# The gated delta loop of a 16-stage kernel: block rows loaded one pass earlier, and the level masks multiplied by VectorE

## The chip, the core and the metric

The kernel runs on one core of a Trainium2 chip. The metric is the device time of one execution in microseconds (us). Three runs of the kernel before gave 2592.07, 2596.14 and 2597.77 us; the median is 2596.14 us.

## The reference

The kernel computes a chain of 16 stages (attention forms, state space layers, feed-forward layers) on 8 sequences of 256 tokens with 128 features, all in float32. The change lies in one of them, the gated delta stage. Its recurrence, for 4 heads with keys of 32 and values of 64 numbers, is in the reference a scan over tokens:

```
S = S * exp(g_t)
kv = einsum('bhk,bhkv->bhv', k_t, S)
delta = (v_t - kv) * b_t
S = S + k_t[..., :, None] * delta[..., None, :]
o = einsum('bhk,bhkv->bhv', q_t, S)
```

## The kernel before

The stage `gated_delta_stage` (L1471) does not scan. It cuts each sequence b (0 to 7) into two chunks u of 128 tokens. For each chunk and head there is a triangular 128 x 128 matrix N (tile `nt`, in `ln_xc` or `ln_sq`), made of key products and decays, and the kernel needs the inverse X of the identity plus N, and its transpose. It builds it in two parts.

First the 16 x 16 blocks on the diagonal. There are 64 of them for a sequence, and they are laid one to a partition. SyncE's queue (SP) does the move through DRAM: `to_blocks(b)` stores N whole (`delta_u`, 512 KB) and loads the blocks (`delta_ub`, 64 KB); VectorE's `substitute(b, first, end)` (L2112) computes 15 rows of the inverse, each with one TENSOR_TENSOR (L2122) and one TENSOR_REDUCE (L2126) of 1 to 225 elements on 64 partitions, and copies the transpose (L2130), which raises `w_done`; `from_blocks(b)` stores the result and its transpose into diagonal places (`delta_x`, twice 64 KB), waits, and loads them back whole (`x16`, in tile `delta_xi`, twice 512 KB). The working tile `delta_w` is single, so row 0 of substitution b+1 also waits for the stores of b (`w_stored`). `delta_ub` has two halves.

Then three levels (lv = 4, 5, 6) double the block size from 16 to 128. A level takes, for each u: a masked copy of N in `bm` (L1991, GpSimd, 128 x 512 elements, both inputs in SBUF); `first_product` (L1712, TensorE); a copy out of PSUM (L1900, ScalarE); `second_product` (L1722, and L1726 but for the last level); and `subtract` on VectorE (L2140 and L2145). `bm` has two buffers, so a mask waits for the first product two levels back.

The loop over b runs in the order that is written out by hand for each engine. One lap takes the levels of b, the substitution of b+1 in pieces between subtracts (rows 0-3, 4-7, 8-11, 12-14), the decay terms, masks and products of b+2 (`decay_sums`, `products`, `masked_products` L2109), and the state and output work of b-1 (`delta_first` L1733 and what follows). TensorE's `delta_first(b-1)` waits until `masked_products(b+2)` has freed its PSUM banks. GpSimd also makes the decay terms (L1976) and the causal mask (L1983) of b+2. SyncE runs everything in one line: to_blocks(0), from_blocks(0), to_blocks(1), then for each b from_blocks(b), to_blocks(b+1). The start of lap b is called T(b) below: the start of `first_product(b, 4, 0)`, the first L1712 with `delta_xi`.

Of the kernel before, what the change touches and what calls it, by code (L numbers as in the profile page):

```python
# [17 lines left out]
ALU = mybir.AluOpType  # L18
# [4 lines left out]
SEQS = 8  # L23
# [1447 lines left out]
def gated_delta_stage(K):  # L1471
# [8 lines left out]
    nc = K.nc  # L1480
# [4 lines left out]
    FIRST, BS, AHEAD = 4, 16, 2  # L1485
    NL = LEVELS - FIRST
    st = Stage(nc, "delta")
# [35 lines left out]
    level_mask = {lv: ct[:, toks(2 + lv - FIRST, P)] for lv in range(FIRST, LEVELS)}  # L1523
# [20 lines left out]
    nt = lambda b: nts[(b % 4) // 2][:, b % 2]  # L1544
# [22 lines left out]
    with nc.Block() as block:  # L1567
        @block.sync
        def _(sp):
            sp.dma_start(wt[:, :], K.d["delta_w"]).then_inc(st.w_ready, 16)  # L1570
            sp.dma_start(ct[:, :], K.d["delta_c"]).then_inc(st.c_ready, 16)
            sp.wait_ge(st.zeroed, 1)
            for i in range(4):
                sp.dma_start(full(dram_x[i, :]), gam[:, :, :, :].rearrange("p u h n -> p (u h) n")).then_inc(st.z_stored, 16)

            def to_blocks(b):
                sp.wait_ge(st.nt_done, 2 * b + 2)
                if b >= 2:
                    sp.wait_ge(st.u_loaded, 16 * (b - 1))
                sp.dma_start(full(dram_u[b % 2, :]), nt(b).rearrange("p u h n -> p (u h) n")).then_inc(st.u_stored, 16)  # L1580
                sp.wait_ge(st.u_stored, 16 * (b + 1))
                if b >= 2:
                    sp.wait_ge(st.w_done, b - 1)
                sp.dma_start(ub[:, b % 2], blocks(dram_u[b % 2, :])).then_inc(st.u_loaded, 16)

            def from_blocks(b):
                sp.wait_ge(st.w_done, b + 1)
                if b == 0:
                    sp.wait_ge(st.z_stored, 64)
                if b >= 2:  # L1590
                    sp.wait_ge(x_loaded[b % 2], 32 * (b // 2))
                    sp.wait_ge(st.xt_new, 2 * NL * (b - 2) + 2)
                    sp.wait_ge(st.x_new, 2 * (NL - 1) * (b - 2) + 2)
                for i in range(2):
                    sp.dma_start(blocks(dram_x[2 * (b % 2) + i, :]), w16[:, i]).then_inc(st.w_stored, 16)
                sp.wait_ge(st.w_stored, 32 * (b + 1))
                for i in range(2):
                    sp.dma_start(x16[i][:, b % 2].rearrange("p u h n -> p (u h) n"), full(dram_x[2 * (b % 2) + i, :]))\
                        .then_inc(x_loaded[b % 2], 16)

            to_blocks(0)
            from_blocks(0)
            to_blocks(1)
            for b in range(1, SEQS):
                from_blocks(b)
                if b + 1 < SEQS:
                    to_blocks(b + 1)

        @block.tensor
        def _(pe):  # L1610
# [349 lines left out]
        @block.gpsimd  # L1960
        def _(pool):
            for i in range(2):
                p = nc.gpsimd.memset(xi[i][:, :, 0:PAD], 0.0)
            p.then_inc(st.edge, 1)
            nc.gpsimd.memset(gam[:, :, :, :], 0.0).then_inc(st.zeroed, 1)
            pool.wait_ge(st.c_ready, 16)
            pool.wait_ge(st.conved, 4)
            for i in range(2):
                p = nc.gpsimd.memset(xi[i][:, :, :], 0.0)
            pool.wait_ge(st.g_done, 1)  # L1970

            def decay_terms(b):
                for u in range(2):
                    if b >= 1:
                        pool.wait_ge(st.lg_ready, 2 * (b - 1) + u + 1)
                    nc.gpsimd.tensor_tensor(gl[:, u], heads(after),  # L1976
                                            g[:, H * (2 * b + u):H * (2 * b + u + 1)].unsqueeze(2).to_broadcast([P, H, P]),
                                            ALU.mult).then_inc(st.gl_done, 1)

            def causal(b):  # L1980
                for u in range(2):
                    pool.wait_ge(st.gam_exp, 2 * b + u + 1)
                    nc.gpsimd.tensor_tensor(gam[:, u], gam[:, u], heads(upto), ALU.mult).then_inc(st.gam_masked, 1)  # L1983

            def level(b, lv):
                n = NL * b + lv - FIRST
                for u in range(2):
                    pool.wait_ge(st.nt_done, 2 * b + u + 1)
                    if n >= 2:
                        pool.wait_ge(st.y_ready, 2 * (n - 2) + u + 1)  # L1990
                    nc.gpsimd.tensor_tensor(bm[:, n % 2, u], nt(b)[:, u], heads(level_mask[lv]), ALU.mult)\  # L1991
                        .then_inc(st.bm_done, 1)

            for b in range(AHEAD):
                decay_terms(b)
                causal(b)
            level(0, 4)
            for b in range(SEQS):
                level(b, 5)
                if b + AHEAD < SEQS:  # L2000
                    decay_terms(b + AHEAD)
                    causal(b + AHEAD)
                level(b, 6)
                if b + 1 < SEQS:
                    level(b + 1, 4)

        @block.vector
        def _(dve):
# [123 lines left out]
            def subtract(b, lv, u):  # L2132
# [9 lines left out]
                if lv < LEVELS - 1:  # L2142
                    if lv > FIRST:
                        dve.wait_ge(st.x_new, 2 * ((NL - 1) * b + lv - FIRST - 1) + u + 1)
                    nc.vector.tensor_tensor(xm[:, u], x16[1][:, b % 2, u] if lv == FIRST else xm[:, u],  # L2145
                                            bank4(K.ps[:, 2 * u + 1, :]), ALU.subtract).then_inc(st.x_new, 1)

            def new_state(b):
                dve.wait_ge(st.s_ready, b + 1)
                nc.vector.tensor_tensor(state[:, :], K.ps[:, 5, 0:H * VD], s_mask, ALU.mult).then_inc(st.s_done, 1)  # L2150
# [11 lines left out]
            dve.wait_ge(st.gb_ready, NJ)  # L2162
            masked_products(0)
            masked_products(1)
            substitute(0, 0, BS - 1)
            for b in range(SEQS + 1):
                now, ahead, last, sub = b < SEQS, b + AHEAD < SEQS, b >= 1, b + 1 < SEQS
                if now:
                    if sub:
                        substitute(b + 1, 0, 4)  # L2170
                    subtract(b, 4, 0)
                    if sub:
                        substitute(b + 1, 4, 8)
                    subtract(b, 4, 1)
                    if sub:
                        substitute(b + 1, 8, 12)
                if ahead:
                    masked_products(b + AHEAD)
                if now:
                    if sub:  # L2180
                        substitute(b + 1, 12, 15)
                    subtract(b, 5, 0)
                    subtract(b, 5, 1)
                if last:
                    new_state(b - 1)
                    residual(b - 1)
                if now:
                    subtract(b, 6, 0)
                    subtract(b, 6, 1)
            for c in range(CC):  # L2190
                for j in range(NJ):
                    dve.wait_ge(st.on_rstd, at(c, j))
# [1825 lines left out]
```

## Time and profile before

| | |
|---|---|
| median of three runs | 2596.14 us |
| profiled execution, its own time | 2595.97 us |
| its span | 2594.2 us |
| PE busy / DVE busy / ACT busy / POOL busy | 2178.6 / 1745.1 / 1437.3 / 718.5 us |
| mean granted TensorE clock | 0.922 of full |
| the stage's loop, T(0) to T(7) | 1328.70 to 1543.66 us |

PE is TensorE, DVE VectorE, ACT ScalarE, POOL GpSimd, SP SyncE. The span lies between the first and the last instruction; the profiled execution's own time is 1.8 us longer and lies within the three runs. Times of the stage are given from the start of the span. A busy share over the whole span says little here, since the 16 stages have different limits, so the rows come from the stretch of the loop.

### The profile page before, as it was taken

The page shows a single profiled execution, that of the slowest core. Times are in us where ns is not written, and L with a number is a line of the kernel's source. Part 1 is how long each engine was busy: PE and PEld are TensorE (multiplying, and loading weights), DVE is VectorE, ACT ScalarE, POOL GpSimd, SP SyncE. Part 2 cuts the span into 40 slices and gives each one's busy share as a digit, 9 for nine tenths or more (in the row PEclk, how much of TensorE's full clock was granted, in tenths as well). Part 3 has the DMA queues.
Part 4 walks back from the last instruction along what each step waited for, and adds up shares of the span by engine and source line. Part 5 has one row for each costly group of instructions (what it writes and reads, how often), then busy time and mean ns, then how long its engine had stood idle before and what let it go on. Part 6 is the DMA issues. An engine that isn't in the chain of part 4 may idle for free. (4 is left out here: it accounts for less than half of the span.)

```text
span 2594.2 us, 43133 instructions
## 1 busy us (share of the span) xinstructions
PE 2178.6 (84%) x15292; PEld 1484.0 (57%) x15292; DVE 1745.1 (67%) x4383; ACT 1437.3 (55%) x3696; POOL 718.5 (28%) x472
## 2 busy tenths in 40 slices
PE   5999988999986999986447887777776989889998
PEld 4878865665543656553347773433423767665657
DVE  6777758878846888765556663356465989646874
ACT  3555546787754877766311116564544767235762
POOL 0000005554502645430133330000010879133000
PEclk9999998999998999999668898888986989887998
DMA  1000011011102011101022220000001222100010
GB/s 58 14 14 19 9 61 31 20 32 23 25 6 78 22 26 26 26 13 50 1 64 56 56 47 1 12 12 3 7 13 33 82 74 74 68 12 1 2 68 18
DMA packets 79492, 81.47 MB, mean 31 GB/s; under 512 B 28688, under 2 KB 64272, under 8 KB 78256
## 3 DMA queue, kind: packets, MB, share of 16 engines
q1 hardware_dynamic: 79280, 78.72, 10.6%
q8 instruction: 124, 2.03, 0.3%
q14 instruction: 88, 0.72, 0.1%
HBM read 53.94 MB, written 8.52 MB: 24 GB/s over the span
## 5 line engine op out<-in xcount | busy, mean ns | idle before, releaser
L1142 POOL TENSOR_TENSOR window_s<-window_s,window_soft 128x512 f32<-128x512 f32 x128 | 133.1, 1041 | 301.1 <-DVE window_soft L1172 301.1
L1232 DVE CUSTOM_DVE_ANT_0 window_s<-ps,window_mask,window_nrn 128x128 f32<-128x128 f32 x512 | 148.6, 346 | 95.7 <-PE ps L900 52.3
L1063 ACT ACTIVATE window_s<-window_s,window_soft 128x128 f32<-128x128 f32 x512 | 197.8, 394 | 2.5 <-DVE window_soft L1232 2.5
L3177 DVE TENSOR_TENSOR_SCAN mamba_bx<-ps,mamba_ab 128x256 f32<-128x256 f32 x256 | 154.6, 667 | 20.2 <-PE ps L2963 20.2
L1150 POOL TENSOR_TENSOR window_pa<-window_pa,window_pb 128x1024 f32<-128x1024 f32 x64 | 151.3, 2364 | 39.3 <-DVE window_pb L1214 39.3
L833 PE MATMUL ps<-window_wa,window_sh 128*128 128x512 f32 x256 | 128.8, 628 | 26.3 <-DVE window_pb L1214 14.6
L3347 ACT ACTIVATE rope_p<-ps,rope_mx 128x128 f32<-128x128 f32 (+1 forms) x256 | 104.3, 419 | 52.9 <-DVE rope_mx L3401 52.9
L2960 PE MATMUL ps<-mamba_m,mamba_xt 128*128 128x129 f32 x512 | 102.9, 283 | 29.8 <-ACT mamba_m L3035 20.6
L1073 ACT ACTIVATE window_pt<-ps 128x512 f32<-128x512 f32 x128 | 69.7, 595 | 85.6 <-PE ps L911 85.5
L3065 POOL TENSOR_TENSOR h<-mamba_bx,mamba_cbr 128x1024 f32<-128x1024 f32 x32 | 89.3, 2796 | 96.6 <-DVE mamba_bx L3177 96.1
L580 POOL TENSOR_TENSOR linattn_y<-linattn_y,linattn_wa 128x512 f32<-128x512 f32 x24 | 28.3, 1180 | 302.5 <-DVE linattn_xn L619 302.5
L3035 ACT ACTIVATE mamba_m<-mamba_step,mamba_b_tm 128x129 f32<-128x129 f32 (+1 forms) x256 | 78.4, 389 | 60.7 <-PE ps L2963 57.1
L83 PE MATMUL ps<-x,consts 128*128 128x512 f32 x120 | 72.3, 759 | 45.7 <-PEq L53 40.1
L2960 PEld LDWEIGHTS ps<-mamba_m,mamba_xt 128*128 128x128 f32 x512 | 82.1, 196 | 49.5 <-issue 49.5
L2963 PE MATMUL ps<-mamba_m,mamba_xt 128*128 128x128 f32 x512 | 100.8, 278 | 0.0
L1063 ACT ACTIVATION_READ_ACCUMULATOR window_s<-window_s,window_soft 128x1 f32 x512 | 99.6, 195 | 0.0
L417 PE MATMUL ps<-linattn_h,linattn_wb 128*128 128x512 f32 x192 | 95.9, 604 | 1.8 <-ACT linattn_h L493 1.8
L3053 POOL MEMSET mamba_xi<- 128x48 f32 x1 | 0.1, 148 | 350.3 <-POOLq L53 350.3
L3065 POOL TENSOR_TENSOR ln_xc<-mamba_bx,mamba_cbr 128x1024 f32<-128x1024 f32 x32 | 90.0, 2813 | 22.0 <-DVE mamba_bx L3177 21.5
L1900 ACT ACTIVATE delta_ym<-ps 128x512 f32<-128x512 f32 x48 | 28.7, 597 | 119.0 <-PE ps L1712 119.0
L426 PE MATMUL ps<-linattn_wb,linattn_hid 128*128 128x128 f32 x768 | 89.7, 275 | 0.0
L426 PEld LDWEIGHTS ps<-linattn_wb,linattn_hid 128*128 128x128 f32 x768 | 87.7, 192 | 0.0
(614 smaller groups left out, 6201.3 us busy)
## 6 DMA issues: line engine op xcount, KB each, us to landing
mamba_cbr<-mamba_c SPq DMA_DIRECT2D x32, 512.0 KB, 3.6
window_vs<-window_vt SPq DMA_DIRECT2D x64, 128.0 KB, 2.3
delta_xi<-delta_x SPq DMA_DIRECT2D x16, 512.0 KB, 4.7
switch_w<-in_switch_w SPq DMA_DIRECT2D x4, 2048.0 KB, 10.1
window_wa<-in_window_wa SPq DMA_DIRECT2D x4, 1152.0 KB, 6.7
linattn_wb<-in_linattn_wb SPq DMA_DIRECT2D x6, 513.0 KB, 3.5
window_wb<-in_window_wb SPq DMA_DIRECT2D x4, 537.5 KB, 7.8
window_sh<-y SPq DMA_DIRECT2D x16, 128.0 KB, 3.7
```

The source lines that it names most:

```text
L417: nc.tensor.matmul(K.ps[:, B_H + c % 2, :], w1(s, c), h[:, 1, s % 2, :], start=True, stop=True)\
L426: mm = nc.tensor.matmul(K.ps[:, B_O, toks(t, P)], hid[:, s % 2, c, toks(t, P)], w2(s, c), start=(c == 0), stop=(c == CH - 1))
L833: mm = nc.tensor.matmul(K.ps[:, B_Q + a, :], sh[:, tok(k)], w_qkv(l, a), start=True, stop=True)
L1063: a = nc.scalar.activation(s[:, k % 2, e, c, :], s[:, k % 2, e, c, :], ACT.Exp, scale=-1.0, bias=soft[:, k % 2, e, 1, c:c + 1], accum_out= ...
L1142: nc.gpsimd.tensor_tensor(s[:, k % 2, e], s[:, k % 2, e], soft[:, k % 2, e, 3, :].unsqueeze(2).to_broadcast([P, QC, P]), ALU.mult)\
L1150: nc.gpsimd.tensor_tensor(own, own, pb[:, :, :, :].rearrange("p a h d -> p (a h d)"), ALU.add)\
L1232: v = nc.vector.tensor_tensor_reduce(s[:, k % 2, e, c, :], K.ps[:, B_S + e, toks(c, P)], mask[:, k % 2, :], nrn[:, k % 4, h:h + 1], 3e38, ...
L2960: nc.tensor.matmul(out[:, at0:at0 + P + 1], xt[:, TH * H + 2 * q, toks(c, P)], m[:, (k // CC) % 2, 2 * q, :], start=(q % 2 == 0), stop=Fal ...
L2963: mm = nc.tensor.matmul(out[:, at0 + P:at0 + LEN], xt[:, TH * H + 2 * q + 1, toks(c, P)], m[:, (k // CC) % 2, 2 * q + 1, 0:P], start=False ...
L3065: nc.gpsimd.tensor_tensor(cg_buf(k), g_buf(k), cbr[:, (k // CC) % 4, :], ALU.mult).then_inc(st.cg_ready, 1)
L3177: g = nc.vector.tensor_tensor_scan(g_buf(k)[:, LEN * q:LEN * (q + 1)], K.ps[:, v_bank(k) + q // 2, at0:at0 + LEN], a_buf(k)[:, LEN * q:LEN ...
L3347: a = nc.scalar.activation(p[:, n % 2, e, part_of(t)], K.ps[:, 2 * (n % 2) + e, part_of(t)], ACT.Exp, bias=mx[:, n % 4, t, e:e + 1], accum ...
```

## The change

SyncE's two functions become four, and their order changes: the store and load of the blocks of b+1 stand ahead of the store and load of the result of b. The wait of the second launch (`xt_new`, `x_new`) moves from the store to the load. The level masks leave GpSimd for VectorE, with the same waits; GpSimd keeps decay terms and causal masks. VectorE's pieces of the substitution become rows 0-6, 7-8, 9, 10-12, 13-14.

```diff
-            to_blocks(0)
-            from_blocks(0)
-            to_blocks(1)
+            store_u(0)
+            load_u(0)
+            store_u(1)
+            load_u(1)
+            store_w(0)
+            load_x(0)
             for b in range(1, SEQS):
-                from_blocks(b)
                 if b + 1 < SEQS:
-                    to_blocks(b + 1)
+                    store_u(b + 1)
+                    load_u(b + 1)
+                store_w(b)
+                load_x(b)
...
-            for b in range(AHEAD):
+            for b in range(SEQS):
                 decay_terms(b)
                 causal(b)
-            level(0, 4)
-            for b in range(SEQS):
-                level(b, 5)
-                if b + AHEAD < SEQS:
-                    decay_terms(b + AHEAD)
-                    causal(b + AHEAD)
-                level(b, 6)
-                if b + 1 < SEQS:
-                    level(b + 1, 4)
...
+            def level(b, lv):
+                n = NL * b + lv - FIRST
+                for u in range(2):
+                    dve.wait_ge(st.nt_done, 2 * b + u + 1)
+                    if n >= 2:
+                        dve.wait_ge(st.y_ready, 2 * (n - 2) + u + 1)
+                    nc.vector.tensor_tensor(bm[:, n % 2, u], nt(b)[:, u], heads(level_mask[lv]), ALU.mult)\
+                        .then_inc(st.bm_done, 1)
...
             masked_products(1)
+            level(0, 4)
             substitute(0, 0, BS - 1)
             for b in range(SEQS + 1):
                 now, ahead, last, sub = b < SEQS, b + AHEAD < SEQS, b >= 1, b + 1 < SEQS
                 if now:
+                    level(b, 5)
                     if sub:
-                        substitute(b + 1, 0, 4)
+                        substitute(b + 1, 0, 7)
                     subtract(b, 4, 0)
                     if sub:
-                        substitute(b + 1, 4, 8)
+                        substitute(b + 1, 7, 9)
                     subtract(b, 4, 1)
                     if sub:
-                        substitute(b + 1, 8, 12)
+                        substitute(b + 1, 9, 10)
                 if ahead:
                     masked_products(b + AHEAD)
                 if now:
+                    level(b, 6)
                     if sub:
-                        substitute(b + 1, 12, 15)
+                        substitute(b + 1, 10, 13)
                     subtract(b, 5, 0)
+                    if sub:
+                        substitute(b + 1, 13, 15)
                     subtract(b, 5, 1)
                 if last:
                     new_state(b - 1)
...
                     subtract(b, 6, 0)
                     subtract(b, 6, 1)
+                    if sub:
+                        level(b + 1, 4)
```

## Rows read from the trace of the kernel before

**Rows 1.** Busy time by engine between lap starts: stretch, length, engines, clock, DMA share, GB/s.

```profile
1328.70:1358.87 30.17, 22.16 (x177) 21.43 (x177) 19.61 (x45) 4.78 (x8) 12.18 (x10) 0.83 0.25 58
...
1392.20:1423.41 31.21, 25.42 (x218) 23.72 (x216) 19.65 (x48) 6.32 (x12) 12.27 (x10) 0.89 0.24 56
...
1519.15:1543.66 24.51, 20.21 (x171) 18.48 (x169) 17.84 (x44) 5.50 (x11) 7.58 (x6) 1.00 0.24 52
```

**Rows 2.** Timeline of SyncE's queue: start, length, instruction.

```profile
1319.38 1.34 SPq L1595 DMA_DIRECT2D delta_x<-delta_w  x2
...
1379.92 1.30 SPq L1595 DMA_DIRECT2D delta_x<-delta_w  x2
...
1384.31 1.06 SPq L1580 DMA_DIRECT2D delta_u<-ln_sq  x1
1390.38 0.60 SPq L1584 DMA_DIRECT2D delta_ub<-delta_u  x1
...
1534.46 1.30 SPq L1595 DMA_DIRECT2D delta_x<-delta_w  x2
```

**Rows 3.** Timeline of VectorE, substitution of b = 0, before the loop.

```profile
1307.89 0.41 DVE L2122 TENSOR_TENSOR delta_tmp<-delta_w,delta_ub 64x1 f32<-64x1 f32 x1
...
1311.77 0.19 DVE L2122 TENSOR_TENSOR delta_tmp<-delta_w,delta_ub 64x25 f32<-64x25 f32 x1
...
1313.14 0.25 DVE L2122 TENSOR_TENSOR delta_tmp<-delta_w,delta_ub 64x64 f32<-64x64 f32 x1
...
1314.88 0.34 DVE L2122 TENSOR_TENSOR delta_tmp<-delta_w,delta_ub 64x121 f32<-64x121 f32 x1
...
1317.12 0.47 DVE L2122 TENSOR_TENSOR delta_tmp<-delta_w,delta_ub 64x196 f32<-64x196 f32 x1
```

**Rows 4.** Timeline of VectorE, first subtract of lap b = 0, then lap b = 2.

```profile
1336.06 0.69 DVE L2140 TENSOR_TENSOR delta_xt<-delta_xi,ps 128x512 f32<-128x512 f32 x1 [0.24 <-PE ps L1726]
...
1393.05 0.15 DVE L2122 TENSOR_TENSOR delta_tmp<-delta_w,delta_ub 64x1 f32<-64x1 f32 x1 [1.43 <-DMA delta_ub<-delta_u]
...
1394.38 0.16 DVE L2126 TENSOR_REDUCE delta_w<-delta_tmp 64x4 f32<-64x16 f32 x1
1397.94 0.69 DVE L2140 TENSOR_TENSOR delta_xt<-delta_xi,ps 128x512 f32<-128x512 f32 x1 [3.40 <-PE ps L1726]
...
1411.19 0.37 DVE L2130 COPY delta_w<-delta_w 64x256 f32<-64x256 f32 x1
```

**Rows 5.** Timeline of GpSimd, at the end of lap b = 2 and in lap b = 3.

```profile
1420.89 2.04 POOL L1976 TENSOR_TENSOR delta_gl<-delta_ct,delta_sm 128x512 f32<-128x512 f32 x2
1426.18 2.50 POOL L1983 TENSOR_TENSOR delta_gam<-delta_gam,delta_ct 128x512 f32<-128x512 f32 x2 [3.25 <-ACT delta_gam L1895]
```

**Rows 6.** Timeline of VectorE beside the last row of Rows 5.

```profile
1427.67 1.02 DVE L2122 TENSOR_TENSOR delta_tmp<-delta_w,delta_ub 64x4 f32<-64x4 f32 x1
```

**Rows 7.** Timeline of TensorE, lap starts and the first work behind the masked products.

```profile
1328.70 2.05 PE L1712 MATMUL ps<-delta_xi,delta_bm 128*128 128x128 f32 x8 [23.27 <-DMA delta_xi<-delta_x]
...
1408.73 1.94 PE L1733 MATMUL ps<-delta_v_tm,delta_xt 128*128 128x64 f32 x8 [4.61 <-DVE delta_pt L2109]
...
1413.98 1.11 PE L1722 MATMUL ps<-delta_xt,delta_ym 128*128 128x128 f32 x8
...
1529.22 1.00 PE L1733 MATMUL ps<-delta_v_tm,delta_xt 128*128 128x64 f32 x8
...
1531.90 1.06 PE L1722 MATMUL ps<-delta_xt,delta_ym 128*128 128x128 f32 x8
...
1543.66 2.02 PE L1712 MATMUL ps<-delta_xi,delta_bm 128*128 128x128 f32 x16 [0.80 <-issue]
```

**Rows 8.** Granted clock behind the wait of 4.61 us: stretch, engines, clock, DMA.

```profile
1407.40:1414.00 6.60, 5.27 (x25) 5.30 (x26) 3.96 (x9) 0.38 (x1) 0.00 (x0) 0.50 0.14 15
```

**Rows 9.** One line each on VectorE and GpSimd: ns min/median/max, both inputs in SBUF.

```profile
L2207 DVE TENSOR_TENSOR x<-x,y x4: 683/684/685, 1604.1 to 1605.9; 128x512 f32<-128x512 f32 x4
L1991 POOL TENSOR_TENSOR delta_bm<-ln_sq,delta_ct x24: 1263/1272/1416, 1369.8 to 1546.2; 128x512 f32<-128x512 f32 x24
```

More of the change, by code:

```diff
@@ L1574, in _, with store_u @@
                 sp.dma_start(full(dram_x[i, :]), gam[:, :, :, :].rearrange("p u h n -> p (u h) n")).then_inc(st.z_stored, 16)
-            def to_blocks(b):
+            def store_u(b):
                 sp.wait_ge(st.nt_done, 2 * b + 2)
@@ L1580, in to_blocks, with load_u @@
                 sp.dma_start(full(dram_u[b % 2, :]), nt(b).rearrange("p u h n -> p (u h) n")).then_inc(st.u_stored, 16)
+            def load_u(b):
                 sp.wait_ge(st.u_stored, 16 * (b + 1))
@@ L1584, in to_blocks, with store_w @@
                 sp.dma_start(ub[:, b % 2], blocks(dram_u[b % 2, :])).then_inc(st.u_loaded, 16)
-            def from_blocks(b):
+            def store_w(b):
                 sp.wait_ge(st.w_done, b + 1)
@@ L1591, in from_blocks, with load_x @@
                     sp.wait_ge(x_loaded[b % 2], 32 * (b // 2))
+                for i in range(2):
+                    sp.dma_start(blocks(dram_x[2 * (b % 2) + i, :]), w16[:, i]).then_inc(st.w_stored, 16)
+            def load_x(b):
+                if b >= 2:
                     sp.wait_ge(st.xt_new, 2 * NL * (b - 2) + 2)
                     sp.wait_ge(st.x_new, 2 * (NL - 1) * (b - 2) + 2)
-                for i in range(2):
-                    sp.dma_start(blocks(dram_x[2 * (b % 2) + i, :]), w16[:, i]).then_inc(st.w_stored, 16)
                 sp.wait_ge(st.w_stored, 32 * (b + 1))
@@ L1983, in causal @@
                     nc.gpsimd.tensor_tensor(gam[:, u], gam[:, u], heads(upto), ALU.mult).then_inc(st.gam_masked, 1)
[L1985 to L1992, printed above, removed]
-            for b in range(AHEAD):
+            for b in range(SEQS):
                 decay_terms(b)
                 causal(b)
-            level(0, 4)
-            for b in range(SEQS):
-                level(b, 5)
-                if b + AHEAD < SEQS:
-                    decay_terms(b + AHEAD)
-                    causal(b + AHEAD)
-                level(b, 6)
-                if b + 1 < SEQS:
-                    level(b + 1, 4)
         @block.vector
```

## Prediction

> **What bounds the kernel now.** I read the busy time between lap starts first. A lap from T(1) to T(6) takes 31 to 33.3 us (160.3 us for five), of which TensorE is busy 25 and VectorE under 22 [rows 1]: neither is full, so a chain of waits sets the lap. The timeline of SyncE's queue is next. The stores of a finished substitution go out at 1379.92, the block store of the next sequence only at 1384.31 and the block load at 1390.38 [rows 2]; the next substitution starts at 1393.05, behind a DMA [rows 4], 13.1 us after the last one ended. Third, VectorE's timeline. Four rows are done by 1394.54. Then it waits 3.40 us for the subtract, which TensorE allows at 1397.94, 5.74 us after T(2) = 1392.20, and from there to the end of the substitution at 1411.56 it works without a gap, 13.6 us [rows 4]. Eleven rows of substitution and the masked products lie in this stretch, and TensorE's `delta_first` starts at 1408.73, behind the masked products and 4.61 us of nothing [rows 7]. From there to T(3) = 1423.41 are 14.7 us. So a lap is 5.7 + 10.8 + 14.7: TensorE's way to the first subtract, VectorE's way to the masked products, TensorE's way to the next lap. Result rows land in good time: T(3) is 11.8 us behind the end of the substitution.
>
> How long they need is seen where TensorE waited for them: 1319.38 to T(0) = 1328.70, and 1534.46 to T(7) = 1543.66, that is 9.3 and 9.2 us from the store's issue to the first product [rows 2, 7]. In the second no block store was behind them in the queue; it is no faster for it.
>
> **The price of each part.**
>
> Blocks ahead: their store needs only the masked products, one lap earlier. Store to load is 6.1 us, load to first row 2.7 [rows 2, 4]. The start of a substitution is then free of DMA, and its rows 0 to 6 can lie before the first subtract. Nothing in VectorE's 3.4 us gap stops them.
>
> Rows: free of GpSimd, rows 0-3 take 1.5 us (1393.05 to 1394.54 [rows 4]), rows 4-6 1.37, rows 7-9 1.74, rows 10-12 2.24, rows 13-14 and the copy 2.26 up to the store's issue [rows 2, 3]: 9.1 together.
>
> Masks: six a lap on VectorE. The trace has none of this kind there; the nearest row is an add of two SBUF tiles of the same 128 x 512, four in 1604.1 to 1605.9, so 0.60 us each from start to start [rows 9]. The other end is GpSimd's own 1.27 us [rows 9]. I take 0.60, as it is the engine and the shape; 3.6 us a lap, against 3.7 us of GpSimd time in twos that leave it. Those of levels 4 and 5 stand before the first subtract, where VectorE is idle; level 6 (1.2 us) stands behind the masked products, on the path.
>
> GpSimd beside VectorE: a 64x4 multiply took 1.02 us while GpSimd worked [rows 5, 6], and rows like it 0.15 when it did not [rows 4]. In a lap GpSimd will start its causal masks 2.77 us after T, as now (1426.18 less 1423.41), run 2.50, then the decay terms, 2.04 [rows 5]: busy from T+2.8 to T+7.3. The SBUF — State Buffer page of the Trainium skill, "Who interferes with whom", says that a VectorE instruction with two SBUF inputs contends with a GpSimd one that reads SBUF, and that the later one is blocked until the first ends. The trace agrees (1.02 against 0.15), and by this rule the new masks, which have two SBUF inputs, could be held too.
>
> The lap, from T: the first subtract at T+5.74. It and the next three like it are pairs of 0.60, so 1.2 each. Subtract to 6.94; row 7 held until 7.31 by GpSimd, rows 7 and 8 to 8.4; subtract to 9.6; row 9 (0.63) to 10.25; four masked products (2.4) to 12.65; level 6 to 13.85; rows 10-12 to 16.1; subtract to 17.3; rows 13-14 and copy to 19.5. TensorE: `delta_first` at 12.8, and at full clock it and the first second_product take 2.68 us (1529.22 to 1531.90 [rows 7]), to 15.5, in time for the subtract at 16.1. So the substitution ends at T+19.5. Its result needs 9.2 us more: **28.7 us**. Without that wait the lap would be shorter: from the start of the other second_product (1413.98) to T(3) were 9.43 us [rows 7]; 15.5 + 9.43 is 24.9, and the subtract of that product comes 1.9 later than it did beside it, since rows 13-14 stand in front: 26.8. So **the result load becomes the bound**, by 1.9 us a lap. Those 1.9 us let VectorE run ahead: masks of levels 4 and 5 (2.4 us) and rows 0-6 (2.9) start some 2.6 us before T and end near T+2.7, just as GpSimd begins. If they did not, each row would be held up to 1.0 us, and the next lap would start later behind the same load, with the slack back.
>
> SyncE: the block store goes out at T+12.05 (the third masked product), lands by 18.15, its load is issued by 18.75, and the result's store stands behind it, at 19.5. A margin of 0.75 us, so I charge nothing; were a block store 1 us slower, 0.3 us a lap.
>
> Before the loop: the substitution of b = 0 took 1307.89 to 1319.38, 11.5 us [rows 2, 3]; now two masks (1.2) and 9.1 without GpSimd's masks beside it: T(0) 1.15 us earlier. Lap 0: TensorE comes back at half clock after 23 us of waiting, and the first subtract was 7.36 us after T(0) [rows 4, 7]; 28.7 + 1.6 = 30.3, against 30.17: +0.15. Lap 1: lap 0 has no work of a former sequence, so TensorE waits some 5 us for T(1), and I take the same 30.3, against 33.33: -3.0. Laps 2 to 5: 4 x 28.7 = 114.8 against T(6) - T(2) = 126.95 [rows 1]: -12.15. Lap 6 has no products of b+2: first subtract at T+4.0, the end at T+15.0, 24.2 against 24.51: -0.3. Lap 7 has no substitution, and its level 6 masks end before TensorE asks for the subtract: 0. Sum: -1.15 + 0.15 - 3.0 - 12.15 - 0.3 = **-16.45 us**. The profiled run's own 2595.97 less this is 2579.5; it lies 0.17 from the median, so 2580.
>
> **Rivals.**
>
> A, the clock falls as before. Behind the wait of 4.61 us the granted clock was 0.50 for 6.6 us [rows 8], and `delta_first` to the end of the first second_product took 5.25 us (1408.73 to 1413.98) in place of 2.68 [rows 7]. Now the wait is 2.5 us, from T+10.3. If the clock falls still, the subtract of level 5 is at 12.8 + 5.25 + 0.2 = 18.3, not 16.1: +2.2 in each of laps 1 to 5, 11 us: 2590.5. For it: the waits before it (0.6 and 1.0 us) leave TensorE thin between T+8.3 and T+12.8. Against: the shortest wait that it fell behind in laps 1 to 5 was over 4.4 us. The page TensorE: Matmul & The Clock Gate, "HAM oscillation — how this bites in real kernels", says that a wait which recurs in each pass makes each start at the low clock again. The trace agrees for the 4.61 us wait, no more.
>
> B, slower: the masks cost VectorE what they cost GpSimd. With 1.27 each, levels 4 and 5 end 2.7 us later, rows 0-6 fall into GpSimd's 4.5 us and the first subtract slips to T+8.2; level 6 adds 1.34. The end is at T+22.95, the lap 32.2; with the clock of A the subtract adds 0.8: 33. Five laps give 165 against 160.3, +4.7; lap 0 +1.5, lap 6 +1, the start +0.2: +7.4, 2603. It decides when the substitution ends later than T+22.8 (32.0, today's mean lap, less 9.2), from about 1.0 us a mask. For it: the 1.42 us where GpSimd's masks met VectorE [rows 9]. Against: GpSimd is idle at level 6.
>
> C, no gain: only part of it comes, the rows being held in each lap (T+21.3) and SyncE's margin used up, so a lap of 31, or 31.7 with some low clock: 2592 to 2596.
>
> D, the result lands sooner than 9.2 us when its load has the queues to itself; then the lap is 26.8 and the five laps, 0 and 6 give up to 12 us more: 2568. Against: the 9.2 us before T(7), where nothing followed it.
>
> **How the numbers follow.** Forecast 0.53, A 0.20, B 0.06, C 0.13, D 0.08. The likeliest is 2580. The range 2567 to 2592 takes in D, A and part of C, and the masks up to 0.9 us. A difference under 0.2%, 5.2 us, can't be told from none here. Faster is the forecast, D, and most of A: 0.79. Same is C and the rest of A: 0.15. Slower: 0.06.
>
> **What would show it.** Right: laps 2 to 5 near 28.7 us; TensorE waiting about 2 us for the DMA of `delta_xi` at each T; no VectorE wait for `delta_ub`; masks 0.60 us apart; the clock at 1.00 behind the masked products. Wrong: the first L1712 of a lap waiting for no DMA, `delta_first` at half clock (A), or multiplies of about 1 us ahead of the first subtract (B, C).

## The result, and the profile after

| | before | after |
|---|---|---|
| median of 20 runs each, same chip | 2597.64 us (2591.89 to 2601.43) | 2593.12 us (2583.51 to 2599.41) |
| profiled execution, its own time | 2595.97 us | 2593.33 us |
| its span | 2594.2 us | 2591.6 us |
| busy PE / DVE / ACT / POOL | 2178.6 / 1745.1 / 1437.3 / 718.5 us | 2180.3 / 1748.3 / 1437.1 / 657.6 us |
| laps 0 to 6 | 30.2, 33.3, 31.2, 33.3, 31.4, 31.1, 24.5 us | 30.3, 32.1, 31.2, 31.2, 29.8, 31.4, 26.4 us |

The ratio of after to before is 0.9981, 95% interval 0.9973 to 0.9990: 4.9 us faster (2.6 to 7.0), where 16.45 were forecast. 2593.1 is 13 us above the forecast and just outside its range.

The two profiled executions differ by 2.6 us of span. Before the stage the one of after runs 3.6 us later and behind it 4.4 us shorter, in code that is the same. The one large piece of the 3.6 us is a block of eight matmuls of another stage (L83, at 1179.8): it took 6.62 us in the execution of after and 3.67 in that of before, behind the same wait of 2.67 us. The stage itself gives 1.8 us in this pair: T(0) comes 1.3 sooner against the work before it, the laps with the tail (from T(7) to the stage's next block of matmuls) sum to 243.85 us against 244.36. Single executions scatter by more than that, so what follows argues from laps and from medians.

The busy time between lap starts of the kernel after (stretch, length; PE, PEld, DVE, ACT, POOL busy; granted clock, DMA share, GB/s), which answers to [rows 1]:

```profile
1330.98:1361.23 30.25, 22.84 (x176) 22.01 (x177) 17.83 (x40) 4.78 (x8) 4.54 (x4) 0.78 0.26 59
1361.23:1393.34 32.11, 27.15 (x217) 25.38 (x217) 21.15 (x54) 6.32 (x12) 4.54 (x4) 0.86 0.24 56
1393.34:1424.53 31.19, 26.18 (x217) 24.41 (x217) 21.26 (x55) 6.32 (x12) 4.54 (x4) 0.89 0.25 58
...
1516.85:1543.28 26.43, 21.47 (x168) 19.94 (x169) 18.51 (x48) 5.12 (x10) 0.00 (x0) 0.94 0.20 46
```

GpSimd's share fell as meant, from 12.27 to 4.54 us in lap 2. VectorE has six masks more there (3.6 us) and yet only 1.6 us more busy time, 21.26 against 19.65 [rows 1]: the fifteen small multiplies, which GpSimd used to hold, sum to 4.25 us in place of 5.71. The clock is the surprise. In laps 1 to 5 it is no lower than before (0.86, 0.89, 0.94, 0.95, 0.89, against 0.85, 0.89, 0.85, 0.89, 0.89), but the forecast had taken it back to 1.00 from lap 2 on, and that didn't come. Lap 6, at 1.00 before, is at 0.94 and 1.9 us longer.

TensorE's timeline of the kernel after (start, length, instruction, idle time before it), lap starts 0 to 2 and the work behind the masked products of lap 2, against [rows 7]:

```profile
1330.98 2.05 PE L1722 MATMUL ps<-delta_xi,delta_bm 128*128 128x128 f32 x8 [21.96 <-DMA delta_xi<-delta_x]
...
1361.23 2.05 PE L1722 MATMUL ps<-delta_xi,delta_bm 128*128 128x128 f32 x8 [3.45 <-DMA delta_xi<-delta_x]
...
1393.34 1.47 PE L1722 MATMUL ps<-delta_xi,delta_bm 128*128 128x128 f32 x8 [1.97 <-DVE delta_bm L2146]
1394.60 3.28 PE L1695 MATMUL ps<-delta_ct,delta_gl 128*128 128x128 f32 x16
1397.71 1.06 PE L1722 MATMUL ps<-delta_xi,delta_bm 128*128 128x128 f32 x8
...
1407.23 1.59 PE L1743 MATMUL ps<-delta_v_tm,delta_xt 128*128 128x64 f32 x8 [1.81 <-DVE delta_pt L2101]
1408.62 2.02 PE L1732 MATMUL ps<-delta_xt,delta_ym 128*128 128x128 f32 x8
```

Eight products at full clock take 1.06 us (1397.71). At T(2) = 1393.34 they took 1.47, and the sixteen behind them 3.28 us: the clock fell while they ran, behind a wait of 1.97 us. It falls again behind the 1.81 us ahead of `delta_first`. The granted clock of the same stretch, in the columns of the first table, says it directly:

```profile
1392.00:1394.10 2.10, 0.77 (x6) 0.80 (x7) 1.93 (x8) 0.00 (x0) 0.00 (x0) 0.97 0.31 72
1394.10:1397.70 3.60, 3.60 (x20) 3.60 (x19) 1.52 (x9) 1.20 (x2) 0.48 (x1) 0.54 0.02 5
1397.70:1407.70 10.00, 8.19 (x94) 7.79 (x93) 6.90 (x16) 2.39 (x4) 4.06 (x4) 1.00 0.03 9
1407.70:1411.50 3.80, 3.80 (x21) 3.80 (x21) 2.56 (x7) 0.39 (x1) 0.00 (x0) 0.56 0.49 124
```

Twice in this lap TensorE is at the lower of its two levels (1.2 GHz), about 3.3 us each: the first costs 1.6 us at T, the second up to 1.5 us behind the masked products. Laps 1 and 5 have both falls too, laps 3 and 4 the one at T alone. In lap 2 of the kernel before there was one fall, behind the 4.61 us wait, and none at T: its first subtract was at T+5.74 [rows 4, 7, 8].

VectorE's timeline of the same lap, masks at its start, last row ahead of the first subtract, level 6 mask, the subtract of level 5, the end of the substitution, against [rows 4]:

```profile
1390.63 2.49 DVE L2146 TENSOR_TENSOR delta_bm<-ln_sq,delta_ct 128x512 f32<-128x512 f32 x4
...
1395.70 0.20 DVE L2118 TENSOR_REDUCE delta_w<-delta_tmp 64x7 f32<-64x49 f32 x1
1400.66 0.69 DVE L2132 TENSOR_TENSOR delta_xt<-delta_xi,ps 128x512 f32<-128x512 f32 x1 [4.77 <-PE ps L1736]
...
1407.01 1.28 DVE L2146 TENSOR_TENSOR delta_bm<-ln_sq,delta_ct 128x512 f32<-128x512 f32 x2
...
1411.87 0.69 DVE L2132 TENSOR_TENSOR delta_xt<-delta_xt,ps 128x512 f32<-128x512 f32 x1 [1.44 <-PE ps L1736]
...
1414.95 0.37 DVE L2122 COPY delta_w<-delta_w 64x256 f32<-64x256 f32 x1
```

Rows 0 to 6 are done 2.6 us after T, before GpSimd starts, as forecast. Then VectorE has nothing for 4.77 us: the first subtract comes at T+7.32, not T+5.74. The subtract of level 5 waits 1.44 us more, and the substitution ends at T+21.98, not T+19.5. SyncE's queue around it, against [rows 2]:

```profile
1384.17 1.30 SPq L1595 DMA_DIRECT2D delta_x<-delta_w  x2
1387.51 0.99 SPq L1603 DMA_DIRECT2D delta_xi<-delta_x  x2
1406.52 0.36 SPq L1580 DMA_DIRECT2D delta_u<-ln_xc  x1
1409.70 0.60 SPq L1586 DMA_DIRECT2D delta_ub<-delta_u  x1
1415.35 1.30 SPq L1595 DMA_DIRECT2D delta_x<-delta_w  x2
```

The queue is free 5.0 us before the result needs it (1415.35 less 1410.30). From the store at 1384.17 to T(2) are 9.17 us: the result's way is the forecast one, and it ends the lap. The trace puts the 1.97 us at T down to `delta_bm`, and the last of the four masks was done at 1393.12, just ahead of T. But the product at T needs only the first of them, which was done by 1391.31, and the way of the DMA fits at T(1), T(2), T(3), T(5) and T(6) (9.1 to 9.3 us). So I read it as the DMA's wait; the experiment with a longer trip shows that the DMA's way moves T. Before T(4) that way took 10.6 us and before T(7) 9.9: the result's load landed in 5.5 and 5.4 us there, against 4.7 before T(2), and a load of instructions ran in the same stretch. Whether that is the reason isn't shown: beside such a load stand landings of 4.8 us in experiment 1.

The masks by tile, count, ns min/median/max (the first of two like lines), against [rows 9]:

```profile
L2146 DVE TENSOR_TENSOR delta_bm<-ln_xc,delta_ct x24: 674/684/686, 1311.5 to 1499.8; 128x512 f32<-128x512 f32 x24
```

### The profile page after: what moved, and what is told of

Same layout as the page of the kernel before. It is cut to its first block and busy times, and to the rows that moved or that the text cites. A ratio compares the mean times of both kernels' runs of the same rounds, so it can differ in the third digit from the quotient of the medians.

```text
span 2591.6 us, 43133 instructions
## 1 busy us (share of the span) xinstructions
PE 2180.3 (84%) x15292; PEld 1483.7 (57%) x15292; DVE 1748.3 (67%) x4431; ACT 1437.1 (55%) x3696; POOL 657.6 (25%) x424
## 5 line engine op out<-in xcount | busy, mean ns | idle before, releaser
L83 PE MATMUL ps<-x,consts 128*128 128x512 f32 x120 | 75.1, 785 | 45.6 <-PEq L53 40.1
L1910 ACT ACTIVATE delta_ym<-ps 128x512 f32<-128x512 f32 x48 | 28.7, 597 | 133.1 <-PE ps L1722 133.1
## 6 DMA issues: line engine op xcount, KB each, us to landing
switch_w<-in_switch_w SPq DMA_DIRECT2D x4, 2048.0 KB, 10.5
```

## The experiments

All laps are of the profiled execution; times are medians, ratios are to the kernel before on the same chip, with the 95% interval. Four groups ran on different chips, where before had 2596.14, 2597.03, 2598.85 and 2598.63 us, so groups are compared by ratio. Filler is a matmul of a constant into a PSUM bank that is free there; a call is two rows in the profile, some 0.25 us together.

**1. After with the clock held**, by fillers at both places:

```diff
+            def fill(n):
+                for _ in range(n):
+                    nc.tensor.matmul(K.ps[:, 1, 0:P], K.ident, K.ident, start=True, stop=True)
...
+                    if ahead:
+                        fill(6)
                     delta_first(b - 1)
...
                     out_second(b - 1)
+                if b + 1 < SEQS:
+                    fill(10)
```

> The changed kernel with filler matmuls on TensorE (identity by identity, 128 x 128, into a PSUM bank that nobody reads at that time): 10 at the end of each lap, where TensorE waits for the loaded result, and 6 ahead of delta_first, where it waits for the masked products. They add no wait and no dependence. Theory W (the clock took the gain): the granted clock stays at 1.00 at the lap starts and behind the masked products, the first subtract comes 5.7 us after the lap's start and not 7.3, the substitution ends near T+19.5 and laps 2 to 5 fall from 29.8 to 31.4 us to near 28.7; the whole kernel is 9 to 14 us faster than the changed kernel, 2579 to 2584 by the profiled run's scale. Rival R1 (the clock is a symptom, the waits are set by VectorE and DMAs alone): laps as in the changed kernel within 0.5 us, the time the same or a little longer by the fillers. Rival R2 (the masks on VectorE took the gain): the same as R1.

Measured: 2580.15 us, ratio 0.9938 (0.9920 to 0.9956). The busy time between lap starts (columns as above), laps 2 and 3, and TensorE around T(3):

```profile
1393.13:1421.55 28.42, 26.59 (x250) 24.81 (x249) 21.33 (x55) 6.31 (x12) 4.49 (x4) 1.00 0.28 64
1421.55:1450.04 28.49, 26.67 (x250) 24.88 (x249) 21.33 (x55) 6.31 (x12) 4.49 (x4) 1.00 0.27 63
```

```profile
1419.21 2.50 PE L1741 MATMUL ps<-consts 128*128 128x128 f32 x20
1421.55 1.13 PE L1722 MATMUL ps<-delta_xi,delta_bm 128*128 128x128 f32 x8
```

Added work makes the kernel some 11 us faster than after, by the ratios (0.9938 against 0.9981). The first subtract is at T+5.64, the substitution ends at T+18.9, and laps 2 to 5 take 28.4 us, where 28.7 were forecast. The laps with the tail sum to 228.97 us, 15.4 under the before of [rows 1]; the time is 16.0 under its own before. So the forecast's mechanism is there, and the clock was what it lacked. One thing differs: the ten fillers end 9.47 us behind the result's store, some 0.25 us later than the result needs, so TensorE no longer waits at T(2) to T(7).

**2. Before with the clock held**, 14 fillers ahead of its `delta_first` alone:

```diff
+                    if ahead:
+                        fill(14)
                     delta_first(b - 1)
```

> The kernel before with 14 such filler matmuls (3.1 us at full clock) ahead of delta_first, in the wait of 4.5 us for the masked products, and nothing else. Theory W: the clock no longer falls there, delta_first to the end of the first second_product takes 2.7 us in place of 5.25, and laps 1 to 5 shrink by 2 to 2.6 us each where TensorE's chain behind the masked products sets the lap: 8 to 13 us less than the kernel before, more than the whole change brought. Rival R1: no shorter lap, since the next substitution's load (13.1 us behind the last) then sets it: under 3 us. Rival R2 says nothing of it.

Measured: 2591.00 us, 0.9976 (0.9964 to 0.9988), laps mostly 30.3: about 6 us, under the 8 to 13 that I expected. The busy time of laps 2 and 5 (columns as above), and VectorE's timeline of lap 2 (T = 1396.21), start of the substitution:

```profile
1396.21:1426.60 30.39, 26.04 (x247) 24.30 (x245) 21.60 (x48) 6.31 (x12) 12.11 (x10) 1.00 0.26 59
...
1488.38:1518.67 30.29, 27.61 (x246) 25.91 (x244) 21.32 (x48) 6.31 (x12) 10.26 (x8) 0.94 0.26 60
```

```profile
1400.23 1.26 DVE L2128 TENSOR_TENSOR delta_tmp<-delta_w,delta_ub 64x1 f32<-64x1 f32 x1 [4.60 <-DMA delta_ub<-delta_u]
...
1401.70 1.02 DVE L2128 TENSOR_TENSOR delta_tmp<-delta_w,delta_ub 64x4 f32<-64x4 f32 x1
```

The fillers held the clock in laps 1 and 2 alone; in laps 3 to 5 it was at 0.89, 0.94 and 0.94. Where it held, the old order has a floor of its own: the blocks arrive 4.0 us after T, the rows fall beside GpSimd (1.26 and 1.02 us in place of 0.15), and the first subtract is at T+8.25. In lap 5 the first subtract is at T+5.73 and the clock falls, and the lap is as long. So the run shows that the clock is not the old order's only cost; it isn't a clean measure of what a held clock is worth there.

**3 and 4. One half of the change each.** Loads ahead, with the masks left on GpSimd (against after):

```diff
+            level(0, 4)
+            for b in range(SEQS):
+                level(b, 5)
+                if b + AHEAD < SEQS:
+                    decay_terms(b + AHEAD)
+                    causal(b + AHEAD)
+                level(b, 6)
+                if b + 1 < SEQS:
+                    level(b + 1, 4)
...
-            level(0, 4)
             substitute(0, 0, BS - 1)
```

> The changed kernel with the level masks back on GpSimd in their old order; the block loads ahead and the new pieces of the substitution stay. Theory W: VectorE is rid of 1.2 us on the path (level 6) but its short rows meet GpSimd again, up to 1 us each; the result load still sets the lap, at w_done + 9.2 us, the clock still falls behind it: within 5 us of the changed kernel, either way, laps 30 to 32 us. Rival R2 (the masks took the gain): laps near 28.5 us and 10 us or more faster than the changed kernel.

And the masks on VectorE, with SyncE's order and the pieces of the substitution as before (also against after):

```diff
-            store_u(0)
-            load_u(0)
-            store_u(1)
-            load_u(1)
-            store_w(0)
-            load_x(0)
+            to_blocks(0)
+            from_blocks(0)
+            to_blocks(1)
             for b in range(1, SEQS):
+                from_blocks(b)
                 if b + 1 < SEQS:
-                    store_u(b + 1)
-                    load_u(b + 1)
-                store_w(b)
-                load_x(b)
+                    to_blocks(b + 1)
...
-                        substitute(b + 1, 0, 7)
+                        substitute(b + 1, 0, 4)
...
```

> The kernel before with the level masks on VectorE (level 5 at the head of the lap, level 6 behind the masked products, level 4 of the next at the end) and SyncE's order and the pieces of the substitution as they were. Theory W: the masked products end no later, since level 6 stands behind them, and the 0.6 to 1.0 us that rows lost beside GpSimd's masks come back; laps 1 us shorter or equal, 0 to 7 us less than the kernel before. Rival R2: six masks add 3.6 us to a lap whose VectorE work is on the path, 10 us or more slower than the kernel before.

Loads alone: 2598.28 us, 1.0008 (0.9995 to 1.0020). Masks alone: 2591.48 us, 0.9986 (0.9974 to 0.9998). One line of each, laps 3 and 2:

```profile
1425.63:1458.86 33.23, 27.98 (x217) 26.05 (x217) 17.99 (x49) 6.31 (x12) 11.98 (x10) 0.85 0.24 54
```

```profile
1389.31:1421.01 31.70, 25.07 (x218) 23.28 (x217) 25.01 (x56) 6.69 (x13) 4.49 (x4) 0.89 0.22 49
```

The loads, from which I took most of the gain, bring nothing by themselves: TensorE waits 2.1 to 2.8 us at T, the clock is at 0.85 to 0.94 in laps 1 to 5, and GpSimd still holds the rows (the substitution ends at T+21 to T+23.2). By the ratios this run is 7 us above after, where I had expected it within 5. The masks, which rival B feared, bring 3.6 us by themselves, small but with the interval on the faster side. Their sum, -1.5 us, is near the -4.9 of both, within the intervals' width.

**5 and 6. Which wait matters?** After with the 10 fillers at the lap's end alone, and with the 6 ahead of `delta_first` alone.

> The changed kernel with the 10 filler matmuls at the end of each lap only, none ahead of delta_first. Theory W, in its present form (the wait for the result at each lap start is what lowers the clock, 1.6 us of the first subtract; the fall behind the masked products is the second half): the first subtract at T+5.6, laps 2 to 5 near 28.5 if the clock then holds behind the masked products too, near 30.5 if it still falls there. Total 7 to 15 us under the changed kernel. Rival W2 (the wait for the masked products is what does it): within 3 us of the changed kernel.

> The changed kernel with the 6 filler matmuls ahead of delta_first only. Theory W: the clock still falls at the lap starts, the first subtract stays at T+7.3 and the laps at about 30.4 (T+20.6 and 9.2 for the result, and 0.6); the laps that had a second fall (1, 2, 5) lose 1.4 us: 3 to 7 us under the changed kernel. Rival W2: laps 28.5, 12 us or more under it.

Measured: 2580.62 us, 0.9943 (0.9931 to 0.9956), and 2579.74 us, 0.9937 (0.9922 to 0.9952). Two laps of each, the fifth experiment first:

```profile
1420.06:1448.46 28.40, 25.25 (x238) 23.46 (x237) 21.31 (x55) 6.31 (x12) 4.50 (x4) 1.00 0.27 63
1448.46:1478.26 29.80, 26.89 (x238) 25.09 (x237) 21.41 (x55) 6.31 (x12) 4.49 (x4) 0.94 0.26 61
```

```profile
1386.68:1414.91 28.23, 24.41 (x228) 22.58 (x229) 21.33 (x54) 6.32 (x12) 4.50 (x4) 1.00 0.27 64
1414.91:1444.66 29.75, 25.90 (x228) 24.12 (x229) 21.20 (x55) 6.31 (x12) 4.55 (x4) 0.94 0.26 61
```

I expected 3 to 7 us from the second and by the ratios it gave 11.4, the whole of what both places give. So neither wait is the cause by itself. With one of them filled, one lap in two still loses 1.5 us at the other place: with the lap's end filled, the clock falls behind the masked products, with those filled, at T. In experiment 6 the waits at T(2) to T(5) are 2.04, 2.00, 2.04 and 2.06 us, and the first subtract is at T+5.71, 7.33, 5.71 and 7.33: equal waits, and the clock falls behind every other one. The length of the one wait doesn't decide it, within this range.

**7. A longer way for the result.** Experiment 1 with one more fetch of 16 KB, waited for, between the result's store and its load:

```diff
                 sp.wait_ge(st.w_stored, 32 * (b + 1))
+                sp.dma_start(scratch[:, :], K.d["delta_c"][:, 0:32]).then_inc(st.extra, 16)
+                sp.wait_ge(st.extra, 16 * (b + 1))
```

> The first kernel with fillers at both places (e1), and between the store and the load of each result SyncE fetches 16 KB of constants into a tile that nobody reads and waits for it, some 2 to 2.5 us of one more round trip. Theory X (the result's way through DRAM ends each lap): laps 2 to 5 go from 28.4 to between 30.2 and 30.8, one for one, and the whole is 13 to 18 us over e1. Rival Y (TensorE's and VectorE's own chain ends the lap and the result is there in time): laps stay under 29, the whole under 4 us over e1.

Measured: 2600.97 us, 1.0013 (1.0002 to 1.0024). Lap 4, and TensorE at T(5):

```profile
1463.50:1494.95 31.45, 26.84 (x249) 24.88 (x249) 21.32 (x54) 6.31 (x12) 4.50 (x4) 1.00 0.24 58
```

```profile
1494.95 1.13 PE L1725 MATMUL ps<-delta_xi,delta_bm 128*128 128x128 f32 x8 [2.79 <-issue]
```

At the same clock and with the substitution ending at the same T+19.0, the lap is 31.2 to 31.5 us (laps 3 to 5) and not 28.4: 2.8 to 3.0 us more. The fetch itself took 1.7 us, where I had put it at 2 to 2.5, and the load behind it landed in 6.1 us in place of 4.8; why it is slower isn't shown. The time is 19.5 us over experiment 1 by the ratios, above the 13 to 18 expected. The result's way ends the lap, and nothing but the 0.25 us of fillers covered it in experiment 1.

**8. Masks alone with the clock held** (experiment 4 with 14 fillers, as in 2).

> The kernel with the masks on VectorE alone (e4: SyncE's old order, the old pieces) and 14 filler matmuls ahead of delta_first. Theory Z (with the clock held, what is left of the old order's cost is the way from the end of one substitution through result, block store and block load to the next): laps 2 to 5 near 30.3 as in the kernel before with fillers, 2 us a lap over e1, the whole 2588 to 2592; so the loads ahead are worth 8 to 12 us, but only with the clock held. Rival: laps near 28.5 and a time within 3 us of e1, the loads ahead worth nothing.

Measured: 2587.90 us, 0.9963 (0.9950 to 0.9976). Lap 3:

```profile
1418.49:1449.15 30.66, 26.36 (x245) 24.39 (x245) 24.42 (x56) 6.70 (x13) 4.50 (x4) 1.00 0.23 53
```

The clock is at 1.00 and the lap is still 30.7 us (30.4, 30.4 and 29.1 in laps 1, 4 and 5; in lap 2 the clock fell). Beside experiment 1 (0.9938) this is what the loads ahead are worth once the clock holds: about 2 us a lap, 6.5 us in all by the ratios, under the 8 to 12 that I expected.

**9, 10, 11. Can the result come sooner?** All three have fillers (6 ahead of `delta_first`; 4, 4 and 2 at the lap's end). 9 moves rows 7 and 8 ahead of the first subtract and row 9 ahead of the second:

```diff
-                        substitute(b + 1, 0, 7)
+                        substitute(b + 1, 0, 9)
                     subtract(b, 4, 0)
                     if sub:
-                        substitute(b + 1, 7, 9)
-                    subtract(b, 4, 1)
-                    if sub:
                         substitute(b + 1, 9, 10)
+                    subtract(b, 4, 1)
```

10 gives the result's two halves semaphores of their own. The first product needs i = 1 only, so that half goes first, and its load doesn't wait for the other's store:

```diff
-                for i in range(2):
+                for i in (1, 0):
...
-                sp.wait_ge(st.w_stored, 32 * (b + 1))
-                for i in range(2):
+                for i in (1, 0):
+                    sp.wait_ge((st.w_stored, st.w_first)[i], 16 * (b + 1))
```

11 has both.

> The changed kernel with 6 filler matmuls ahead of delta_first and 4 at the end of each lap, and substitution rows 0 to 8 ahead of the first subtract, row 9 between the two subtracts, none between them and the masked products. Theory X (the end of the substitution plus the result's way ends the lap): VectorE has 3 us to spare ahead of the first subtract, of which GpSimd's four operations take part by holding rows 7 and 8; the substitution ends at T+17.9 in place of 18.9, laps 2 to 5 at 27.2, the whole 5 to 8 us under e1 (2572 to 2576). Rival H (GpSimd holds the rows and pushes the first subtract back by 1 us or more): laps 28.2 or longer, no gain.

> The changed kernel with the same 6 and 4 filler matmuls and the old pieces of the substitution; the result's two halves go through DRAM one behind the other with semaphores of their own, the half that the first product reads stored and loaded first, so that its load need not wait for the other store and TensorE need not wait for the other load. Theory X: the way from the end of the substitution to the lap's start falls from 9.2 to 8.0 us or less, laps 2 to 5 to 27.3 or less, the whole 5 us or more under e1. Rival: the two loads share the DMA engines and land together: laps 28.2, time as e1.

> Both edits of e9 and e10, with 6 and 2 filler matmuls. Theory X: the result is then in time, and TensorE's and VectorE's own chain ends the lap, laps 2 to 5 near 26.5, the whole 10 us or more under e1 (2565 to 2570). Rival: 27.2 or more, the sum of the gains not reached because the chain behind the masked products is longer than the 14.0 us reckoned.

Measured, with four runs of each (the three can't be told apart by their intervals): 9, 2568.77 us, 0.9878 (0.9860 to 0.9897), laps 27.3 to 27.4; 10, **2564.86 us**, 0.9869 (0.9854 to 0.9884), laps 27.1; 11, 2568.17 us, 0.9882 (0.9867 to 0.9896), laps 26.8 to 28.4 (the laps near 26.5 that I had expected of it didn't come). The laps of 9 are the expected ones, but by the ratios it is 15.6 us under experiment 1 and not 5 to 8; see the end for a like difference in 10. Lap 3 of 10, and its queue and TensorE before T(4):

```profile
1409.12:1436.21 27.09, 25.26 (x239) 23.47 (x237) 23.19 (x55) 6.32 (x12) 4.49 (x4) 1.00 0.28 67
```

```profile
1428.08 1.30 SPq L1596 DMA_DIRECT2D delta_x<-delta_w  x2
1430.66 1.08 SPq L1604 DMA_DIRECT2D delta_xi<-delta_x  x2
```

```profile
1435.21 1.16 PE L1744 MATMUL ps<-consts 128*128 128x128 f32 x8
1436.21 1.06 PE L1723 MATMUL ps<-delta_xi,delta_bm 128*128 128x128 f32 x8
```

The load leaves 2.6 us after the store, not 3.3, and from store to T(4) are 8.1 us. TensorE runs its output work, its fillers and the next lap without a gap: here the way of the result no longer ends the lap, TensorE does. In 11 the two gains don't add. VectorE's timeline of 11 behind T(4) = 1439.32:

```profile
1442.02 1.27 DVE L2126 TENSOR_TENSOR delta_tmp<-delta_w,delta_ub 64x25 f32<-64x25 f32 x1
...
1447.31 0.67 DVE L2144 TENSOR_TENSOR delta_xt<-delta_xi,ps 128x512 f32<-128x512 f32 x1
```

VectorE is no longer ahead at T. Its rows meet GpSimd, four multiplies are held (0.75 to 1.27 us in place of 0.19 to 0.25), and with nine rows ahead of it the first subtract is at T+7.99 though TensorE is done.

**12. The split without any filler** (experiment 10 less `fill`).

> The changed kernel with the split of the result's way of e10 and no filler matmul anywhere. Theory W says that the waits make the clock fall: the split takes about 1.1 us off the wait at each lap start (2.0 to 0.9), so with no fillers the clock falls in fewer laps, but the wait of 1.8 us for the masked products stays. If one fall a lap is left, the first subtract is at T+5.7 in most laps, the laps lie between 27.1 and 30.0 and the whole 5 to 12 us over e10 (2570 to 2577); if the shorter wait is enough, laps of 27.1 and the time of e10. Rival (the fillers did more than hold the clock): laps of 31 and the time of the changed kernel.

Measured: 2572.31 us, 0.9904 (0.9885 to 0.9923). Lap 3, T(3) on TensorE, and a held multiply on VectorE behind it:

```profile
1419.86:1448.86 29.00, 24.87 (x217) 22.89 (x217) 24.44 (x55) 6.52 (x13) 4.50 (x4) 0.94 0.28 65
```

```profile
1419.86 1.16 PE L1723 MATMUL ps<-delta_xi,delta_bm 128*128 128x128 f32 x8
```

```profile
1422.65 1.27 DVE L2118 TENSOR_TENSOR delta_tmp<-delta_w,delta_ub 64x16 f32<-64x16 f32 x1
```

TensorE doesn't wait at T(3), and the clock doesn't fall there; in laps 1 to 4 one fall a lap is left, behind the 1.77 to 1.83 us of the masked products. The first subtract is at T+6.4 to T+7.5, not at the T+5.7 that I expected, since held rows stand ahead of it. The profiled execution is the slowest of the six (2580.2 us). From the store (1412.66) to T(3) are 7.2 us. Without padding, and without one kind of work more, this version is 20 us under after by the ratios (0.9904 against 0.9981).

## Why the prediction was wrong

**The step that failed** is TensorE's way at two places of the new lap: "the first subtract at T+5.74", and for `delta_first` "at full clock it and the first second_product take 2.68 us". The prediction found the new wait of about 2 us at each T by itself ("the result load becomes the bound, by 1.9 us a lap") and gave it no price but its length. The clock fell behind it: the first subtract was at T+7.2 to T+8.3 in laps 1 to 5, +1.4 to +2.6 us each (for lap 1 the forecast had 1.6 of it). In laps 1, 2 and 5 it fell a second time, behind the masked products (substitution end T+22 to T+22.9, against T+20.5 in laps 3 and 4). Experiments 1, 5 and 6 show this as the cause: matmuls that compute nothing, at either place or both, bring 10 to 11 us back by the ratios, of the 11.5 that are missing (16.45 less 4.9).

**Rival A** had the right kind of mechanism at one of the two places, and 2590.5 us, 2.6 from the result. Its argument against was the error: "the shortest wait that it fell behind in laps 1 to 5 was over 4.4 us". This counts that one wait alone. In the new laps it fell behind 1.97 us at T and behind 1.75 to 1.81 us at the masked products, and in experiment 6 behind every other of four equal waits. That A's sum comes so near is partly chance: it has 2.2 us in each of five laps at one place, and the runs show 1.4 to 1.6 at T in four laps and the second fall in three. So something besides the wait's length counts, perhaps the work around it, which had changed too. The old trace had a sign of it that I overlooked. Its granted clock (columns as in [rows 1]) in the wait for the masked products of lap 1, which began at 1372.61, and of lap 2, which began at 1404.12:

```profile
1372.60:1373.10 0.50, 0.01 (x1) 0.00 (x0) 0.47 (x2) 0.45 (x1) 0.34 (x1) 1.00 0.00 0
1373.10:1377.10 4.00, 0.03 (x1) 0.06 (x1) 3.93 (x8) 0.15 (x1) 0.92 (x1) 0.50 0.00 0
...
1404.10:1407.20 3.10, 0.02 (x1) 0.00 (x0) 2.96 (x7) 0.60 (x1) 1.41 (x1) 1.00 0.00 0
```

In lap 2 the clock held for 3.1 us of the wait, in lap 1 for 0.5 us, and there a wait of 1.84 us stood 1.1 us of work ahead of it (1.18 us in lap 2). The full 4.4 us were not what the fall needed.

The page TensorE: Matmul & The Clock Gate of the Trainium skill, "HAM oscillation — how this bites in real kernels", describes this pattern, a wait for data in each pass after which each pass starts at the low clock. The trace of after agrees for laps 1 to 5; in experiment 6, with waits of the same length, it was every other pass. I had weighed it for the 4.61 us wait alone, and not for the wait that my own forecast created.

**What the runs bear out.** Masks 0.60 us from start to start (four in 2.49 us). Multiplies ahead of the first subtract free of GpSimd, rival B out: masks alone gain 3.6 us. The result's way 9.2 us, one for one on the lap (experiment 7), so rival D is out for this kernel. SyncE had 5.0 us to spare, not 0.75: the block store landed in 3.2 us and not 6.1, and the substitution ended 2.5 us later. T(0) -1.3, forecast -1.15. And the lap itself: 28.7 forecast, 28.4 with the clock held. The time of that run, 2580.15, meets the forecast of 2580 more closely than its own scatter (2576 to 2585) allows one to claim. "Without that wait the lap would be shorter: 26.8" has its run too, 27.1 in experiment 10, with 1.0 us of fillers in it.

**Lap by lap.** Lap 0 as forecast (30.25). Laps 1 to 5 were forecast at 30.3 and four times 28.7, together 145.1 us, and took 155.6: +10.5, of which 1.4 is the longer way of the result before T(4) and not the clock. Lap 6 was forecast at 24.2 and took 26.4, since its first subtract was at T+5.54, not T+4.0, and from its store to T(7) were 9.9 us: +2.2. The tail, expected to be unchanged, takes 31.55 us and not 29.40: TensorE now waits 2.69 us at T(7) and not 0.80 [rows 7], and the clock falls there too (0.89): +2.1. That is 14.9 us of 16.45 less in the profiled execution. The medians, 4.5 us apart, lose somewhat less, 12.

**Where C stands.** 2592 to 2596 with a lap of 31 holds the number, for another reason: rows were not held and SyncE's margin was not used up.

## What to carry to other kernels

When an edit turns slack into a short wait of TensorE in every pass, price the wait twice: at its length, and with the work behind it at the lower clock, even where waits as short did no visible harm in the old trace. A filler of constant matmuls ahead of the wait is a cheap test of that price, and it tells at once whether the edit or the clock is at fault. Then take the wait away and don't pad it: two halves with semaphores of their own, the needed one first, gave most of the gain with no filler at all (0.9904; 0.9869 with both).

## What the runs showed of the hardware

- The clock fell behind recurring waits of 1.75 to 2.06 us, at T(2) only some 0.6 us after work had begun again (1.47 us for eight products, then 3.28 for sixteen; 0.97 granted up to 1394.10, 0.54 behind it). Of four waits of 2.00 to 2.06 us in a row, it fell behind two, in turn (experiment 6). Behind a wait of 2.67 us in code that is the same, eight matmuls took 3.67 us in one execution and 6.62 in another. What decides, no run here shows.
- A block store of 512 KB landed in 3.2 us alone (1406.52 to 1409.70) and in 6.1 us when it was issued just behind the result's loads (before, 1384.31 to 1390.38 [rows 2]).
- GpSimd held a short VectorE multiply for up to 1.1 us whatever its size (1.27 us for 64x16 and for 64x25), so what counts is the number of such multiplies that fall into its time, and whether there is slack: two of them (1.29 and 0.99 us) moved nothing in experiment 10 (first subtract at T+5.63), four cost 1.8 to 2.3 us in experiments 12 and 11.
- Single executions of one kernel spread over 16 us in 20 runs (after), more than the whole effect of the change.

Open: whether experiment 10 is faster with fewer fillers at the lap's end, where TensorE runs without a gap and they take 1.0 us a lap, was not tried. Nor was it followed up where the gain of experiment 10 over 1 comes from in full: by the ratios it is 18 us, laps 0 to 6 give 10.8 of them (188.7 against 199.6) and the shorter wait for T(0) 2.3 (19.70 against 21.98); the tail takes back 0.5 (29.89 against 29.41). The rest lies outside the stage, in code that is the same, so the laps put the gain of the split nearer to 13 us than to 18.
